# The start of a fused low-rank and FFN kernel: scaled factors, the first half of F and the first block in another order

## The diff under test

Coefficients: before, one transfer copies 8 numbers to 128 partitions, 16 times each. After, ScalarE's queue loads them as one row of 8, VectorE spreads the row to 128, one matmul turns it into a column, and VectorE copies that out of PSUM. SCALING goes into `af` instead of into the addition. Each half of `af` and `bf` comes in one transfer instead of two. `bf_hi` of half 0 is made by VectorE instead of ScalarE.

F, half 0: chunks 0 to 3 as before (VectorE adds). For chunks 4 to 7 ScalarE copies the raw piece of F into PSUM (`set_ft`), TensorE adds the low rank on top of it there, and ScalarE and VectorE read the sum from PSUM. All eight `f_lo` of half 0 are made by VectorE; before, four were GpSimd's.

The raw pieces pass through six slots instead of four. Block 0 is written out in groups (`first_block`), with the low rank of chunks 4 to 7 inside it, and half 1's low-rank chunks stand elsewhere. There are 5 warm-up matmuls instead of 11.

```diff
@@ -31,22 +31,29 @@
 LANG_BIAS = 5.0
 SCALING = 2.0
 BELOW = -3.0e38
-RAW = 4
-WARM_UP = 11
+RAW = 6
+WARM_UP = (1, 4)
 KB = 1024
-PIECES = [("F00", 0), ("W0", 1), ("F01", 2), ("F02", 3), ("F03", 0), ("W1", 1), ("W2", 2),
-          ("F10", 3), ("F11", 0), ("F12", 1), ("F13", 2),
+PIECES = [("F00", 0), ("F01", 2), ("W0", 1), ("F02", 3), ("F03", 4), ("W1", 5), ("W2", 0),
+          ("F10", 1), ("F11", 2), ("F12", 3), ("F13", 4),
           ("W3", 0), ("W4", 1), ("W5", 0), ("W6", 1), ("W7", 0), ("W8", 1)]
 W_ROWS = [0, 4, 1, 5, 2, 6, 3, 8, 7]
 W_SLOT = [0, 1, 2, 0, 1, 0, 1, 0, 1]
-FT_BANK = [4, 5, 6, 7, 1, 2, 3, 4, 5, 6, 7, 1, 4, 5, 6, 7]
+FT_ORDER = [(0, 0), (0, 1), (0, 2), (0, 3), (1, 0), (1, 1), (1, 2), (0, 4), (0, 5), (0, 6), (0, 7),
+            (1, 3), (1, 4), (1, 5), (1, 6), (1, 7)]
+FT_BANK = {hc: b for hc, b in zip(FT_ORDER, [4, 5, 6, 7, 1, 2, 3, 4, 5, 6, 7, 6, 7, 1, 2, 3])}
+FT_MADE = {hc: n + 1 for n, hc in enumerate(FT_ORDER)}
+FT_SET = [(0, c) for c in range(KH, KD)]
+FT_ADDED = {hc: n + 1 for n, hc in enumerate([(0, c) for c in range(KH)] + [(1, c) for c in range(KD)])}
 BLOCKS = [(0, 0), (1, 0), (2, 0), (0, 1), (1, 1), (2, 1), (3, 0), (3, 1), (4, 0), (4, 1), (5, 0), (5, 1),
           (6, 0), (6, 1), (7, 0), (8, 0), (8, 1), (7, 1)]
-M_BANK = [0, 2, 1, 3, 4, 5] + [n % 6 for n in range(6, len(BLOCKS))]
+M_BANK = [0, 4, 5, 6, 7, 1] + [n % 6 for n in range(6, len(BLOCKS))]
 B11, B21, B22, BF = "B11", "B21", "B22", "BF"
 B12 = "B12"
...
                 "S1": 144, "S3": 148, "S4": 152}
         x_op = {k: at(f"x_{k}", kb, [P, 2, KH, P], f32r) for k, kb in X_AT.items()}
-        raw = [at(f"raw{s}", 184 + 4 * s, [P, 1024]) for s in range(RAW)]
...
             dram |= {f"F{h}{q}": ffn_w[h, q] for h in range(NH) for q in range(KD // 2)}
             def load_low_rank(h):
-                sp.dma_start(lora[:, AF_STAGE[h], :], lora_a[:, halves[h]]).then_inc(af_loaded[h], 16)
-                sp.dma_start(lora[:, BF_STAGE[h], :], lora_b[:, halves[h]]).then_inc(bf_loaded[h], 16)
-                if h == 0:
-                    sp.dma_start(coef[:, :], lora_weights.rearrange("(e a) -> e a", a=1)
-                                 .unsqueeze(1).to_broadcast([E, R, 1])).then_inc(coef_loaded, 16)
-            ended = {"F03": [(ft0_even_lo, 1), (ft0_odd_lo, 1)], "W1": [(w_lo_done, 1), (w_front_lo, 1)],
-                     "W2": [(ft0_even_lo, 2), (ft0_odd_lo, 2)], "F10": [(ft0_even_lo, 3), (ft0_odd_lo, 3)],
-                     "F11": [(ft0_even_lo, 4), (ft0_odd_lo, 4)], "F12": [(w_lo_done, 2), (w_front_lo, 2)],
-                     "F13": [(w_lo_done, 3)], "W3": [(ft1_lo, 4)], "W4": [(ft1_lo, 6)],
+                stage = lora[:, AF_STAGE[h]:BF_STAGE[h] + 1, :].rearrange("p n o -> p (n o)")
+                sp.dma_start(stage, lora_ab[h]).then_inc(ab_loaded[h], 16)
+            ended = {"W2": [(ft0_lo, 2)], "F10": [(w_lo_done, 1), (w_front_lo, 1)],
+                     "F11": [(ft0_lo, 4)], "F12": [(ft_set, 2)], "F13": [(ft_set, 4)],
+                     "W3": [(w_lo_done, 3)], "W4": [(ft1_lo, 2)],
                      "W5": [(w_lo_done, 4)], "W6": [(w_lo_done, 5)], "W7": [(w_lo_done, 6)], "W8": [(w_lo_done, 7)]}
             load_low_rank(0)
             for name, slot in PIECES:
...
@@ -323,20 +331,34 @@
         @block.scalar
         def _(act):
             def hi_af(h):
-                act.wait_ge(af_loaded[h], 16)
-                nc.scalar.activation(af_hi[:, halves[h]], lora[:, AF_STAGE[h], :], ACT.Copy).then_inc(af_hi_done, 1)
+                act.wait_ge(ab_loaded[h], 16)
+                nc.scalar.activation(af_hi[:, halves[h]], lora[:, AF_STAGE[h], :], ACT.Copy, scale=SCALING)\
+                  .then_inc(af_hi_done, 1)
             def hi_bf(h):
-                act.wait_ge(coef_loaded, 16)
-                act.wait_ge(bf_loaded[h], 16)
+                act.wait_ge(coef_ready, 1)
+                act.wait_ge(ab_loaded[h], 16)
                 nc.scalar.activation(bf_hi[:, halves[h]], lora[:, BF_STAGE[h], :], ACT.Copy, scale=coef[:, 0:1])\
-                  .then_inc(bf_hi_done, 1)
+                  .then_inc(bf_hi_done[h], 1)
+            def set_ft(*chunks):
+                for c in chunks:
+                    piece = f"F0{c // 2}"
+                    act.wait_ge(ft_added, FT_ADDED[0, c - KH])
+                    act.wait_ge(raw_loaded[slot_of[piece]], loaded[piece])
+                    nc.scalar.activation(ps[:, FT_BANK[0, c], :], raw[slot_of[piece]][:, halves[c % 2]], ACT.Copy)\
+                      .then_inc(ft_set, 1)
             def hi_ft(h, *chunks):
                 for c in chunks:
-                    act.wait_ge(ft_added, KD * h + c + 1)
-                    nc.scalar.activation(f_hi[h][:, c, :], raw[slot_of[f"F{h}{c // 2}"]][:, halves[c % 2]],
-                                         ACT.Copy).then_inc(ft_hi_done, 1)
+                    if (h, c) in FT_SET:
+                        act.wait_ge(ft_product, FT_MADE[h, c])
+                        src = ps[:, FT_BANK[h, c], :]
+                    else:
+                        act.wait_ge(ft_added, FT_ADDED[h, c])
+                        src = raw[slot_of[f"F{h}{c // 2}"]][:, halves[c % 2]]
+                    nc.scalar.activation(f_hi[h][:, c, :], src, ACT.Copy).then_inc(ft_hi_done, 1)
             def hi_w(n):
                 slot = slot_of[f"W{n}"]
...
                     act.wait_ge(c_done[12], q - 1)
                 nc.scalar.activation(c, bias_row[:, halves[1]], ACT.Copy).then_inc(c_set, 1)
+            act.dma_start(coef_raw[:, :], lora_weights.rearrange("(a e) -> a e", a=1)).then_inc(coef_loaded, 16)
             hi_af(0)
-            hi_bf(0)
             hi_af(1)
+            hi_bf(1)
             hi_ft(0, 0, 1)
-            hi_bf(1)
             hi_w(0)
-            hi_ft(0, 2, 3, 4, 5, 6, 7)
+            hi_ft(0, 2, 3)
+            set_ft(4, 5, 6, 7)
+            hi_ft(0, 4, 5, 6, 7)
             hi_w(1)
             hi_w(2)
+            hi_ft(1, 0, 1, 2)
             read_block(0)
-            hi_ft(1, 0, 1, 2, 3)
+            hi_ft(1, 3, 4)
             read_block(1)
-            hi_ft(1, 4, 5, 6, 7)
+            hi_ft(1, 5, 6, 7)
             read_block(2)
             read_block(3)
...
             pool.wait_ge(ident_zero, 1)
             nc.gpsimd.affine_select(out=ident[:, :], in_=ident[:, :], compare_op=ALU.not_equal, fill=1.0,
                                     base=0, pattern=[[-1, P]], channel_multiplier=1).then_inc(ident_ready, 1)
-            lo_ft(0, 0, ft0_even_lo)
-            lo_w(0, start=KH)
-            for c in (2, 4, 6):
-                lo_ft(0, c, ft0_even_lo)
-            lo_w(1, start=KH)
+            for n in range(2):
+                pool.wait_ge(w_front_lo, n + 1)
+                lo_w(n, start=KH)
             lo_w(2)
             for c in range(KD):
-                lo_ft(1, c, ft1_lo)
+                lo_ft1(c)
             lo_w(3)
             for n in range(4, KD + 1):
                 lo_w(n)
...
             def lo_af(h):
                 dve.wait_ge(af_hi_done, h + 1)
-                nc.vector.tensor_tensor(af_lo[:, halves[h]], lora[:, AF_STAGE[h], :],
-                                        af_hi[:, halves[h]].bitcast(f32), sub).then_inc(af_lo_done, 1)
+                nc.vector.scalar_tensor_tensor(out=af_lo[:, halves[h]], in0=lora[:, AF_STAGE[h], :], scalar=SCALING,
+                                               in1=af_hi[:, halves[h]].bitcast(f32), op0=mult, op1=sub)\
+                  .then_inc(af_lo_done, 1)
+            def spread_coef():
+                dve.wait_ge(coef_loaded, 16)
+                nc.vector.tensor_scalar(coef_wide[:, :].rearrange("p (e r) -> p e r", r=R),
+                                        coef_raw[:, :].unsqueeze(2).to_broadcast([1, E, R]), 1.0, None, mult)\
+                  .then_inc(coef_spread, 1)
+                dve.wait_ge(coef_turned, 1)
+                nc.vector.tensor_scalar(coef[:, :], ps[:, COEF_BANK, 0:1], 1.0, None, mult).then_inc(coef_ready, 1)
+            def hi_bf0():
+                dve.wait_ge(coef_ready, 1)
+                dve.wait_ge(ab_loaded[0], 16)
+                nc.vector.tensor_scalar(bf_hi[:, halves[0]], lora[:, BF_STAGE[0], :], coef[:, 0:1], None, mult)\
+                  .then_inc(bf_hi_done[0], 1)
             def lo_bf(h):
-                dve.wait_ge(bf_hi_done, h + 1)
+                dve.wait_ge(bf_hi_done[h], 1)
                 nc.vector.scalar_tensor_tensor(out=bf_lo[:, halves[h]], in0=lora[:, BF_STAGE[h], :],
                                                scalar=coef[:, 0:1], in1=bf_hi[:, halves[h]].bitcast(f32),
                                                op0=mult, op1=sub).then_inc(bf_lo_done, 1)
@@ -551,14 +592,15 @@
                     piece = f"F{h}{c // 2}"
                     half = raw[slot_of[piece]][:, halves[c % 2]]
                     dve.wait_ge(raw_loaded[slot_of[piece]], loaded[piece])
-                    dve.wait_ge(ft_product, KD * h + c + 1)
```

(154 more changed lines are left out.)

## The computation

```python
def cond(x, ids, W, Wr, A, B):                  # x (32, 64, 1024)
    base = einsum('btd,od->bto', x, W)          # W (1024, 1024)
    logits = einsum('btd,ed->bte', x, Wr) + 5.0 * one_hot(ids, 8)[:, None, :]
    topw, topi = top_k(logits, 2)
    gates = sum(one_hot(topi, 8) * softmax(topw)[..., None], axis=-2)
    h = einsum('btd,erd->bter', x, A)           # 8 experts, rank 16
    return base + 2.0 * einsum('bter,bte,eor->bto', h, gates, B)

def ffn(y, lora_A, lora_B, W, bias, lora_weights):
    h = einsum('bsd,nrd->nbsr', y, lora_A)      # 8 factors, rank 16
    coef = (2.0 * lora_weights)[:, None, None]
    return einsum('bsd,od->bso', y, W) + bias + einsum('nbsr,nor->bso', h, lora_B * coef)

out = x + ffn(cond(x, ids, W1, Wr, A, B), lora_A, lora_B, W2, bias, lora_weights)
```

## Baseline

| | before |
|---|---|
| time, median of 3 runs | 328.58 us (328.48 to 328.79) |
| profiled execution | 328.95 us, its span 327.1 us |
| TensorE matmul busy | 320.6 us, 98% |
| TensorE weight load busy | 268.8 us, 82% |
| VectorE busy | 184.1 us, 56% |
| ScalarE busy | 92.8 us, 28% |
| GpSimd busy | 37.0 us, 11% |
| DMA, whole span | 36.48 MB, mean 112 GB/s |
| chain that ended last | PE 93%, DMA 2%, DVE 2%, ACT 1%, issue 1%, SPq 1% |

### One profiled run, no edit

How to read it: one execution, slowest core, us unless ns; L and a number is a source line. 1 busy time by engine, 2 the same in 40 slices (tenths; PEclk the granted TensorE clock), 3 DMA queues, 4 the chain that set the end, 5 groups by cost and what they waited for, 6 DMA issues and landing times.

```text
span 327.1 us, 4146 instructions
## 1 busy us (share of the span) xinstructions
PE 320.6 (98%) x1542; PEld 268.8 (82%) x1542; DVE 184.1 (56%) x415; ACT 92.8 (28%) x161; POOL 37.0 (11%) x27
## 2 busy tenths in 40 slices
PE   6999999999999999999999999999999999999996
PEld 5778888888888889988888898898898888888884
DVE  1956157264440398868917826835844863871621
ACT  3666143333240533323203301311221320320000
POOL 0678432022202000000000000000000000000000
PEclk9999999999999999999999999999999999999999
DMA  6784211012012534265064054144234315310012
GB/s 190 280 242 145 108 66 64 0 64 67 0 64 66 132 128 163 95 198 190 0 213 172 3 180 157 51 134 142 112 99 159 128 48 195 145 64 34 32 43 85
DMA packets 17083, 36.48 MB, mean 112 GB/s; under 512 B 2984, under 2 KB 4008, under 8 KB 17064
## 3 DMA queue, kind: packets, MB, share of 16 engines
q1 hardware_dynamic: 17064, 36.22, 33.2%
HBM read 27.83 MB, written 8.39 MB: 111 GB/s over the span
## 4 chain that ended last, share of the span: by engine, by line
PE 93%; DMA 2%; DVE 2%; ACT 1%; issue 1%; SPq 1%; POOL 0%; DVEq 0%
PE ps L965 47%; PE ps L914 10%; PE ps L912 10%; PE ps L909 9%; PE ps L954 9%; PE ps L976 2%; PE ps L975 2%; PE ps L974 2%; DMA lora<-in_lora_a 2%; ACT f_hi L338 1%; DVE raw L555 1%; DVE f_lo L560 1%; PE ps L985 1%; POOL f_lo L508 0%; PE ps L887 0%
## 5 line engine op out<-in xcount | busy, mean ns | idle before, releaser
L788 DVE TENSOR_TENSOR x_nat<-ps,x_nat 128x512 f32<-128x512 f32 x56 | 38.5, 691 | 72.3 <-PE ps L976 62.0
L965 PE MATMUL ps<-diff,x_S 128*128 128x512 f32 x288 | 68.6, 393 | 0.0
L965 PEld LDWEIGHTS ps<-diff,x_S 128*128 128x128 f32 x288 | 53.5, 188 | 10.9
L912 PE MATMUL ps<-f_lo,w_hi 128*128 128x512 f32 x144 | 56.3, 391 | 0.3 <-POOL f_lo L508 0.3
L909 PE MATMUL ps<-f_hi,w_lo 128*128 128x512 f32 x144 | 56.1, 390 | 0.1
L965 PE MATMUL ps<-direct,x_A 128*128 128x512 f32 x192 | 44.8, 389 | 0.0
L965 PEld LDWEIGHTS ps<-direct,x_A 128*128 128x128 f32 x192 | 36.0, 188 | 7.5
L914 PE MATMUL ps<-f_hi,w_hi 128*128 128x512 f32 x144 | 35.6, 389 | 0.0
L391 ACT ACTIVATE x_S<-raw_S 128x512 fp32r<-128x512 f32 x32 | 19.1, 628 | 56.9 <-PE ps L965 46.4
L912 PEld LDWEIGHTS ps<-f_lo,w_hi 128*128 128x128 f32 x144 | 27.0, 188 | 6.6 <-POOL f_lo L508 0.7
L909 PEld LDWEIGHTS ps<-f_hi,w_lo 128*128 128x128 f32 x144 | 27.0, 188 | 6.1 <-ACT f_hi L338 0.5
(11 more groups left out here) (93 smaller groups left out, 320.7 us busy)
## 6 DMA issues: line engine op xcount, KB each, us to landing
raw_A<-in_xt SPq DMA_DIRECT2D x32, 256.0 KB, 3.1
x_nat<-in_xn SPq DMA_DIRECT2D x16, 512.0 KB, 4.1
out_t<-x_nat SPq DMA_DIRECT2D x32, 256.0 KB, 2.1
raw<-in_w_blocks SPq DMA_DIRECT2D x9, 512.0 KB, 3.2
raw<-in_ffn_w SPq DMA_DIRECT2D x8, 512.0 KB, 5.3
lora<-in_lora_a SPq DMA_DIRECT2D x2, 256.0 KB, 4.4
lora<-in_lora_b SPq DMA_DIRECT2D x2, 256.0 KB, 4.5
bias_row<-in_bias SPq DMA_DIRECT2D x1, 512.0 KB, 4.0
```

Source lines behind the costliest of these rows:

```text
L788: nc.vector.tensor_tensor(quarter, ps[:, 3 * (q % 2) + bank, :], quarter, add).then_inc(done, 1)
L912: nc.tensor.matmul(dst, hi[:, c, :], f_lo[h][:, c, :], start=False, stop=False)
L965: ins = nc.tensor.matmul(dst, x[:, i, c, :], right(RIGHT[name], c, j), start=(first and n == 0), stop=(n == 3 * KH - 1), skip_group_check= ...
```

## Measured

Run time stayed within half a per cent, down by 0.4%.

| | before | after |
|---|---|---|
| time, median | 328.61 us (6 runs, five of them 328.31 to 328.79, one 1106.94) | 327.16 us (6 runs, 326.88 to 327.37) |
| ratio | | 0.996, interval 0.995 to 0.9971 |
| profiled execution, its span | 328.95 us, 327.1 us | 327.13 us, 325.3 us |
| first low-rank matmul | 7.02 us | 4.81 us |
| second low-rank half landed | 8.77 us | 7.65 us |

What made one run of the kernel before take 1106.94 us is not known; without it the median is 328.58. The change gains 1.45 us by the medians and 1.8 us between the two profiled executions (the one of before was 0.34 us above its median). All of it lies in front of the end of block 0.

A forecast was written before the change was run, and what follows sets the result against it. TensorE bounds the kernel, so only waiting before block 0's end can go: 19.4 us plus 0.7 for three moved matmuls gives 20.1 against 22.66, 2.5 gained, taken as 2.3. Predicted 326.3 us, range 325.2 to 327.8.

The forecast's parts named there:

- only idle time in front of the end of block 0 could be gained: Start of kernel: TensorE runs on without a gap that matters after block 0 (22.66 us); only earlier idle and waiting can go.
- bf_hi and the first matmul would come some 2 us earlier: Start of block 0: bf_hi at about 4.9 us, first matmul at 5.0 instead of 7.02.
- the late second half: Second low-rank half, until 8.77 us while 128 small pieces are on the queues, would land at about 7.3.
- ScalarE's chain: Block 0, ScalarE the tight engine: f_hi 3 near 12.2 us, last set_ft near 14.7, last f_hi near 17.2 instead of 19.52.
- the last one, from the last f_hi to the end of block 0: TensorE behind the last f_hi: one hi, four lo-hi, four hi-lo matmuls, about 2.1 us; block 0 ends near 19.4.
- 0.2 us for fewer warm-up matmuls: Kernel start: early matmuls may be slow with fewer warm-up matmuls, so 2.3 us gain taken instead of 2.5.
- The way to the other side: ScalarE's four extra passes (2.4 us) and F's last piece put last f_hi past 20.5 us; 329.4 us; slower 0.06.

## Review

### Why the forecast was right, and what it had wrong

The main cause of the 1.45 us gained is that one transfer of 128 pieces of 4 bytes is gone from the start; it pays only together with the new way of adding chunks 4 to 7, told below. With the change complete but that transfer issued again into a tile that nobody reads, the kernel took 328.44 us, ratio 1.0003 to before [0.9993, 1.0013], instead of 0.996. The transfer held up what was issued behind it: the second half of the low-rank factors landed at 9.14 us instead of 7.65, and the first piece of W, for which ScalarE waits next in its program order, let its pass begin at 11.67 us instead of 10.30. This second wait ends last, and from it on all moved by the same 1.37 us: f_hi of chunk 3 from 12.40 to 13.77, the end of block 0 from 20.20 to 21.57. Without it the second half would have held ScalarE nearly as long, as the wait for W is only 0.34 us, and 0.23 with the transfer back. Of the 1.49 us of the second half, 0.85 is its later issue (2.49 instead of 1.64 us) and 0.64 its longer way (6.65 instead of 6.01 us). That each half now comes in one transfer is not what brings it early: with the row put alone into the old kernel, and two transfers for each half, the second half of `af` was there at 7.26 us instead of 8.77. From 3.5 to 5.0 us the transfers moved 112 GB/s before, 371 after, and 126 with the unread pieces, though before the 16 DMA engines were busy 0.93 of that time and after 0.99. The Trainium skill, page "DMA: Bandwidth & Descriptors", section Specifications, says that transfers below 512 B make the engine read, modify and write; these windows agree that such packets go with a low rate (127 of 185 packets under 512 B at 112 GB/s), but no run here shows that mechanism.

The gain needs a second part as well. With chunks 4 to 7 of F's first half added by VectorE again the kernel took 328.35 us, ratio 0.9995, as TensorE waited for f_hi of chunk 7, whose sum VectorE began only at 17.00 us. And the row of coefficients put alone into the old kernel gave 328.15 us, ratio 0.9977: there VectorE reached chunks 2 and 3 at 12.37 us instead of 9.62. The trace shows two delays: the old order of VectorE's work, and slow matmuls, as this kernel too has 5 warm-up matmuls instead of 11: its first six matmuls took 2.94 us instead of 1.82, which used up the head start. How much is due to which was not run. The shares do not add up: at the end of block 0 the two single undoings (the transfer back, the additions back on VectorE) cost 1.37 and 1.13 us, more than the 1.78 gained in all. The two were not undone together, so how they share the gain stays open. What the other parts (six slots, the joint transfer, the order of TensorE's work) bring each was not run.

Point by point:

- That only idle time in front of the end of block 0 could be gained was right: behind it both kernels take 304.4 us.
- That bf_hi and the first matmul would come some 2 us earlier was right (forecast 5.0 us, measured 4.81), but this early start is worth little. With the old transfer feeding the factors the first matmul came at 7.11 us and block 0 ended at 21.74; with the pieces unread it came at 5.02 and block 0 ended at 21.57. That is 0.17 us for 2.1 us of earlier start (the medians, 329.01 us from runs spread over 3.7 us and 328.44, do not tell the two apart: their intervals to the kernel before overlap). The other half of the argument, the late second half, carried it (forecast to land at 7.3, measured 7.65).
- ScalarE's chain came out near the forecast: f_hi of chunk 3 near 12.2 (12.40 measured), last set_ft near 14.7 (14.45), last f_hi near 17.2 (17.21). Part of this is luck. The forecast had no wait for the first piece of W, 0.34 us, nor that each pass begins a little before the one in front has ended. And the last f_hi was to follow from ScalarE's own passes; it followed from TensorE's low-rank product of chunk 7, which ended at 16.58 us: with one more ScalarE pass put in front of it, it ended at 17.29, only 0.08 later.
- The step that failed is the last one, from the last f_hi to the end of block 0: "Behind it TensorE has one hi, four lo-hi and four hi-lo matmuls, about 2.1", block 0 ending at 19.4. This counted what depends on the last f_hi, and not what was still queued in front of it. Behind chunk 3's hi-hi matmul TensorE had 32 matmuls to do, 7.25 us from 12.95, and so ended at 20.20; the last f_hi's matmul ran at 18.16 with f_hi ready at 17.21. One more ScalarE pass in front of the last four f_hi left the time at 327.19 us; the same pass in front of f_hi of chunks 2 and 3 made it 327.67. This term, 0.8 us too small, is why 2.5 us was summed and 1.78 came; the medians show 1.45.
- The forecast allowed 0.2 us for fewer warm-up matmuls. With the extra pass in front of f_hi of chunks 2 and 3 TensorE ran at half its rate up to 8.3 us (0.43 us between matmuls instead of 0.23), and f_hi of chunk 0 came at 8.80 as in the changed kernel (8.82), where the full rate held from 6.2 us. The slow rate cost nothing there, as ScalarE was waiting for the second half. In the old kernel with the row alone it did cost, as told above.
- The way to the other side, that ScalarE's four extra passes would bound the block, is refuted: they take 2.14 us at a time when VectorE is the scarcer engine, and with the additions given back to VectorE the block ends 1.13 us later.

### What to carry to other kernels

At the start of a kernel, price a small transfer by what stands behind it: 0.5 KB in 128 pieces cost here about what the change gained. When a late input is moved, look for the next item in each engine's program order that waits for another input; an early start in front of it was worth 0.17 us here. That next item need not be the one meant: here it was a third transfer, the first piece of W. And when summing from the last operand to the end of a block, count all that the consumer still has queued, not only what depends on that operand.

### What the runs showed of the hardware that was not expected

- 32 bytes in one row on ScalarE's queue were there 1.19 us after the start of the issue (0.73 to 1.92 us), and the whole way to 128 partitions by VectorE, one TensorE turn and VectorE again ended at 3.03 us. The 128-piece transfer was there at 6.24 us before.
- TensorE's matmuls of 512 columns came 0.43 us apart up to 8.3 us in the changed kernel with one more ScalarE pass in front of f_hi of chunk 2, though the granted clock in the rows reads 1.00 there; 0.43 us for 512 columns is the lower level, 1.2 GHz, and 0.23 the upper, 2.4 GHz. The engine had run only the turn of the coefficients and five small warm-up matmuls before. In the changed kernel itself 0.23 held from 6.2 us on; in the old kernel with the row alone, with the same warm-up, 0.43 held up to 9.7 us. The Trainium skill, page "TensorE: Matmul & The Clock Gate", Part 1, states 426.7 ns between such matmuls while the array is cold; the trace agrees with 0.43 us.
- ScalarE's pass from SBUF into PSUM took 578 ns, from PSUM into SBUF 598 ns and from SBUF to SBUF 627 ns, all of 128x512 floats. The pass into PSUM writes plain floats and the one from SBUF to SBUF fp32r; an extra pass that writes plain floats to SBUF took 619 ns. The Trainium skill, page "ScalarE: Activation LUTs", section "Step-by-step: what each stage is for", says that ScalarE writes PSUM faster than SBUF; the trace agrees, by 49 ns, or by 41 for the same type.
- In the old kernel with the row alone VectorE's af_lo of the second half took 1.41 us, from 9.78, while GpSimd made an f_lo from 9.35 to 10.64 us; that of the first half, with GpSimd idle, took 0.69.
